# Second router in chunks inside the attention, and identity products ahead of known waits

### What does this kernel compute?

```python
shared = silu(x @ sh_up_w + sh_up_b) @ sh_down_w + sh_down_b
logits = xf @ gate_w.T
scores = softmax(logits, axis=-1)
topk_w, topk_i = top_k(scores, 2)
topk_w = topk_w / (topk_w.sum(-1, keepdims=True) + 1e-20)
comb = (one_hot(topk_i, 8) * topk_w[..., None]).sum(axis=1)
h = silu(einsum('nd,edh->neh', xf, up_w) + up_b)
ye = einsum('neh,ehd->ned', h, down_w) + down_b
y = einsum('ned,ne->nd', ye, comb)
return y + shared
```

### What does the change do?

A new class `ChunkRouter` routes 400 tokens (4 batches) at a time. Three chunks are routed within the second attention: a job "RL" makes the logits of one batch (tokens as the stationary side), VectorE and ScalarE take the stages of the chunk between the heads of a later pair, a job "RG" turns the gates, SyncE stores them. The last chunk is routed among the steps of the first expert chunk. The separate router block is gone; loads and splits of the expert weights lie within the first expert chunk, two low parts on GpSimd, the others on VectorE. Also, at the stage changes, `keep_busy` multiplies the 128x128 identity with itself a given number of times into a bank that is not in use.

```diff
+def keep_busy(pe, t, bank, n):
+    for _ in range(n):
+        pe.matmul(bank[:, 0:P], t.ident[:], t.ident[:], start=True, stop=True)
...
 def side_jobs1(batch, h, odd, pair):
...
+    if h == 15 and 2 * pair + older < B - BPC:
+        jobs.append(("RL", older, ()))
+    if odd and h == 1 and routed_chunk(pair - 1) is not None:
+        jobs.append(("RG", batch - 4, ()))
...
 # attention0
+        BUSY_AHEAD = {"XT": 24, "ranks": 8}
...
+                        if name == "tail" and 2 * pair + j.batch == B - 1 and j.kind in BUSY_AHEAD:
+                            keep_busy(pe, t, s_ps[0], BUSY_AHEAD[j.kind])
                         job(name, pair, j)
...
 # experts0
+            keep_busy(pe, t, h_ps[0], 30)
             turn(0)
+            keep_busy(pe, t, h_ps[0], 18)
             for s in range(STEPS + LAG_Y):
...
+            keep_busy(pe, t, h_ps[0], 12)
...
 # attention1
+        BUSY_AHEAD, BUSY_AHEAD_XC = {"OP": 6, "XT": 12}, {0: 28, CLOSED_FIRST: 20}
+        SPLIT_AT, ROUTE_AT = 12, (1, 4, 6, 8, 10, 12, 14)
...
+                elif j.kind == "RL":
+                    turned_in = plan.latest(name, pair, j, "XT")
+                    pe.wait_ge(job_dve, plan.count(turned_in, "dve"))
+                    ins = route.logits(pe, b, bank[0:S, 0:E])
+                elif j.kind == "RG":
+                    ins = route.turn_gates(pe, b // BPC, bank)
...
+                    if local == 0 and h in ROUTE_AT and (c := routed_chunk(pair - 1)) is not None:
+                        if h == ROUTE_AT[0]:
+                            dve.wait_ge(job_dve, plan.count(plan.latest(name, pair, (0, 0), "RL"), "dve"))
+                            route.less_maximum(dve, c, route.logit[:])
+                        else:
+                            route.stage(dve, c, ROUTE_AT.index(h))
...
 # ChunkRouter
+    def logits(self, pe, b, out):
+        for d in range(DC):
+            ins = three_pass(pe, out, [x[:, d, b * S:(b + 1) * S] for x in self.t.xT],
+                             [w[:, d, :] for w in self.t.router_w[1]], d == 0, d == DC - 1)
+        return ins
...
 # experts1
-            def _(pe):
-                router.logits(pe)
-                router.turn_logits(pe)
-                router.turn_gates(pe, range(NTC))
...
+            load(0)
+            load(1)
+            sp.dma_start(b2[:], dram["L1_ffn_down_b"]).then_inc(b2_in, 16)
+            sp.dma_start(gatesT[:, 0:LAST * TC], dram["gates"][:, 0:LAST * TC]).then_inc(gatesT_in, 16)
+            load_gates(0)
...
+                    if name == "first":
+                        if k == 0 and i + 2 < NE and i + 2 not in ON_POOL:
+                            low_of(i + 2)
+                        route_last(s)
...
+                    if name == "first" and at in LOGITS_AT:
+                        j = LOGITS_AT.index(at)
+                        route.logits(pe, BPC * LAST + j, o_ps[0:S, j * E:(j + 1) * E]).then_inc(logits_done, 1)
+                    if name == "first" and at == TURN_AT:
+                        route.turn_gates(pe, 0, o_ps).then_inc(gates_turned, 1)
...
+            keep_busy(pe, t, y_ps[1][0], 14)
             walk(pe, part)
```

More of the change, by code:

```diff
@@ L298, in __init__, with side_jobs0 @@
         self.pair, self.kind, self.batch, self.args, self.step = pair, kind, batch, args, step
-def side_jobs0(batch, h, odd):
+def side_jobs0(batch, h, odd, pair):
     nxt, prev, older = batch + 1, batch - 1, batch - 2
@@ L329, in side_jobs0, with side_jobs1 @@
     return jobs
-def side_jobs1(batch, h, odd):
+def side_jobs1(batch, h, odd, pair):
     after, nxt, prev, older = batch + 2, batch + 1, batch - 1, batch - 2
@@ L349, in side_jobs1, with routed_chunk @@
         jobs.append(("OP", prev, ()))
-    return jobs
+    if h == 15 and 2 * pair + older < B - BPC:
+        jobs.append(("RL", older, ()))
+    if odd and h == 1 and routed_chunk(pair - 1) is not None:
+        jobs.append(("RG", batch - 4, ()))
+    return jobs
+def routed_chunk(pair):
+    return pair // 2 - 1 if pair % 2 == 0 and 2 <= pair < PAIRS else None
 class Plan:
@@ L373, in _listed @@
                 for local in range(self.tail if pair == PAIRS else 2) for h in range(H)
-                for j in side_jobs(local, h, local == 1) if 0 <= 2 * pair + j[1] < B]
+                for j in side_jobs(local, h, local == 1, pair) if 0 <= 2 * pair + j[1] < B]
     def of(self, name, pair, where=None):
@@ L1253, in attention1 @@
         inputs.use_bank(s_ps[SCORE_BANKS - 1])
+        route = ChunkRouter(nc, ctx, t, sem, "ra_")
+        gatesT = sb("gatesT", [E, (NTC - 1) * TC])
+        gates_out = sem("gates_stored")
         w_low = inputs.w_low
@@ L1411, in part @@
                     return
+                if (c := routed_chunk(pair - 2)) is not None:
+                    turn = plan.latest(name, pair, (0, 0), "RG")
+                    sp.wait_ge(job_dve, plan.count(turn, "dve"))
+                    sp.dma_start(dram["gates"][:, c * TC:(c + 1) * TC], gatesT[:, c * TC:(c + 1) * TC])\
+                        .then_inc(gates_out, 16)
                 if name == "tail":
+                    sp.wait_ge(gates_out, 16 * (NTC - 1))
                     return
@@ L1520, in part @@
                 for j in plan.of(name, pair) if name == "prologue" else ():
+                    if j.kind == "XC" and j.batch in BUSY_AHEAD_XC:
+                        keep_busy(pe, t, s_ps[0], BUSY_AHEAD_XC[j.batch])
                     job(name, pair, j)
@@ L1687, in part @@
                         act.copy(o_sums[:], o_ps[:, 0:OC1 * S]).then_inc(o_copied, 1)
+                    if (local, h) == (0, 2) and (c := routed_chunk(pair - 1)) is not None:
+                        route.exponents(act, c)
                     if h == 9 and p is not None:
@@ L1722, in read @@
                     dve.wait_ge(job_act, plan.count(j, "act"))
-                if j.kind == "K":
+                if j.kind == "RL":
+                    wait(dve, route.asked, b // BPC)
+                    ins = dve.tensor_copy(route.logit[:, b % BPC, :], bank[0:S, 0:E])
+                elif j.kind == "RG":
+                    c = b // BPC
+                    ins = dve.tensor_copy(gatesT[:, c * TC:(c + 1) * TC], bank[0:E, 0:TC])
+                elif j.kind == "K":
                     (c,) = j.args
@@ L1811, in _, with __init__ @@
             walk(dve, part)
-class Router:
-    LAST = 8
-    def __init__(self, nc, ctx, t, dram, layer, banks):
+class ChunkRouter:
+    LINKS, LAST = 11, 6
+    def __init__(self, nc, ctx, t, sem, n):
         def sb(name, shape, dt=F32):
             return ctx.enter_context(nc.sbuf_tensor(n + name, shape, dt))
[L1826 to L1917, removed]
@@ new lines, in __init__ @@
+        self.t = t
+        self.logit = sb("logit", [S, BPC, E])
+        self.prob, self.top, self.index = sb("prob", [S, BPC, E]), sb("top8", [S, BPC, E]), sb("index", [S, BPC, E], U32)
+        self.one, self.inv = sb("one_per_token", [S, BPC]), sb("inverse", [S, BPC])
+        self.index_f = sb("index_f", [S, BPC, 2])
+        self.hit = [sb(f"hit{k}", [S, BPC, E]) for k in range(2)]
+        self.gates = sb("gates", [S, BPC, E])
+        self.asked, self.chain, self.exp_done, self.ready = (
+            sem("route_asked"), sem("route_chain"), sem("route_exp"), sem("gates_ready"))
@@ L1919, in per_token @@
     @staticmethod
     def per_token(x, m):
[L1921 to L1936, removed]
-            self.link(dve, dve.tensor_tensor(mix[:, :, 0:3], lang[:, :, 0:3], lang[:, :, 1:4], ALU.add))
-            self.link(dve, dve.tensor_copy(mix[:, :, 3:4], lang[:, :, 3:4]))
-        if k == 2:
-            if L0:
-                for e in range(0, E, 4):
-                    ins = dve.scalar_tensor_tensor(out=logit[:, :, e:e + 4], in0=mix[:], scalar=0.1,
-                                                   in1=logit[:, :, e:e + 4], op0=ALU.mult, op1=ALU.add)
-                self.link(dve, ins)
-            self.softmax_start(dve, prob[:], logit[:, :, 0:E], E)
@@ new lines, in per_token, with turn_gates @@
+        return x[:, :, None].to_broadcast([S, BPC, m])
+    def logits(self, pe, b, out):
[3 more added lines that the diff above has]
+        return ins
+    def turn_gates(self, pe, n, bank):
+        pe.wait_ge(self.ready, n + 1)
+        for j in range(BPC):
+            ins = pe.transpose(bank[0:E, j * S:(j + 1) * S], self.gates[:, j, :], self.t.ident[0:S, 0:S])
+        return ins
@@ new lines, in less_maximum, with exponents, link @@
+    def less_maximum(self, dve, n, logit):
+        self.link(dve, dve.tensor_reduce(self.one[:], logit, AX.X, ALU.max), n, 1)
+        dve.tensor_tensor(self.prob[:], logit, self.per_token(self.one, E), ALU.subtract).then_inc(self.asked, 1)
+    def exponents(self, act, n):
+        act.wait_ge(self.asked, n + 1)
+        act.activation(self.prob[:], self.prob[:], ACT.Exp).then_inc(self.exp_done, 1)
+    def link(self, dve, ins, n, k):
+        ins.then_inc(self.chain, 1)
```

(155 more changed lines are left out.)

63 lines of the change are left out of this document (6 added, 57 removed).

### What does the profiler show before the change?

One profiled execution on the slowest core, in us unless ns is written; L12 is line 12 of the kernel. 1 busy time (PEld: TensorE's weight loads), 2 busy tenths in 40 slices (PEclk: granted clock), 3 DMA queues, 4 the chain that ended last, 5 costly groups with the idle time before them and its releaser, 6 DMA issues. The chain is left out here.

```text
span 1566.4 us, 33909 instructions
## 1 busy us (share of the span) xinstructions
PE 1403.7 (90%) x12036; PEld 1262.7 (81%) x12036; DVE 978.7 (62%) x2334; ACT 903.0 (58%) x2315; POOL 498.5 (32%) x531
## 2 busy tenths in 40 slices
PE   1899999999999999994499999859999999559998
PEld 0678888888888888873499999858888888459997
DVE  5555666666666666664345544358888788466665
ACT  3355555555555555541489888558888788332222
POOL 4112322222222222233466666353333332210000
PEclk9999999999999999996699999979999999879999
DMA  5211111011111111000676776179888886231100
GB/s 168 98 37 37 41 35 38 20 42 43 43 43 43 42 43 43 1 12 8 240 264 220 236 245 225 56 150 185 154 156 160 149 151 115 80 127 43 53 12 22
DMA packets 100331, 151.85 MB, mean 97 GB/s; under 512 B 25942, under 2 KB 86942, under 8 KB 99878
## 3 DMA queue, kind: packets, MB, share of 16 engines
q1 hardware_dynamic: 94662, 142.40, 34.1%
q0 software_dynamic: 4096, 6.57, 1.6%
q10 hardware_dynamic: 1408, 0.72, 0.2%
HBM read 124.24 MB, written 41.91 MB: 106 GB/s over the span
## 5 line engine op out<-in xcount | busy, mean ns | idle before, releaser
L1007 ACT ACTIVATE a_probs<-a_ps_scores,a_minus_max 100x361 f32<-100x361 f32 x256 | 144.0, 563 | 186.4 <-DVE a_minus_max L1070 186.4
L1070 DVE TENSOR_REDUCE a_minus_max<-a_ps_scores 100x2 f32<-100x722 f32 x128 | 116.3, 909 | 106.8 <-PE a_ps_scores L885 105.9
L1626 ACT ACTIVATE a_probs<-a_ps_scores,a_minus_max 100x361 f32<-100x361 f32 x256 | 147.8, 578 | 30.9 <-DVE a_minus_max L1705 30.4
L1077 DVE COPY a_probsT<-a_ps_probsT 121x600 f32<-121x600 f32 x128 | 100.2, 783 | 94.7 <-PE a_ps_probsT L894 92.8
L1705 DVE TENSOR_REDUCE a_minus_max<-a_ps_scores 100x1 f32<-100x361 f32 x256 | 134.1, 527 | 38.3 <-PE a_ps_scores L1490 37.9
L894 PE MATMUL a_ps_probsT<-identity,a_probs 100*121 100x100 f32 x768 | 131.0, 280 | 0.9 <-DVE a_probsT L1077 0.8
L894 PEld LDWEIGHTS a_ps_probsT<-identity,a_probs 100*121 100x121 f32 x768 | 106.7, 184 | 24.9 <-issue 17.2
L103 PE MATMUL a_ps_ring<-a_ctxT_hi,a_wk_hi 128*128 128x362 f32 x320 | 119.5, 373 | 7.9 <-PEq L91 5.6
L1499 PE MATMUL a_ps_probsT<-identity,a_probs 100*121 100x100 f32 x768 | 121.2, 267 | 1.8 <-DVE a_probsT L1711 0.8
L1499 PEld LDWEIGHTS a_ps_probsT<-identity,a_probs 100*121 100x121 f32 x768 | 116.4, 187 | 5.7 <-issue 3.8
L103 PE MATMUL a_ps_ring<-a_wv_hi,a_ctxT_hi 128*121 128x512 f32 (+1 forms) x288 | 113.8, 395 | 0.0
(11 more groups left out here) (378 smaller groups left out, 4585.0 us busy)
## 6 DMA issues: line engine op xcount, KB each, us to landing
e_w_raw<-in_moe_w_dram SPq DMA_DIRECT2D x80, 512.0 KB, 6.4
a_keys_stacked<-keys_scratch SPq DMA_DIRECT2D x96, 181.0 KB
moe_x_scratch<-in_ctxT_dram SPq DMA_DIRECT2D x16, 1008.0 KB
a_ctx_raw<-in_ctxT_dram SPq DMA_DIRECT2D x33, 361.0 KB, 3.2
e_gate<-gates_scratch SPq DMA_DIRECT2D x4, 1600.0 KB, 7.1
keys_scratch<-a_kT_hi SPq DMA_DIRECT2D x16, 362.0 KB, 8.1
keys_scratch<-a_kT_lo SPq DMA_DIRECT2D x16, 362.0 KB, 8.9
e_x_rows<-moe_x_scratch SPq DMA_DIRECT2D x20, 256.0 KB, 2.8
```

The lines of the kernel that those rows point to most:

```text
L1007: act.activation(probs[h % 4][:, 0:SC], s_ps[h % 2][0:S, 0:SC], ACT.Exp, bias=minus_max[:, h % 4:h % 4 + 1], accum_out=row_sum[:, local, h ...
L1070: dve.tensor_reduce(minus_max[:, h % 4:h % 4 + 2], s_both[0:S, :, 0:SC], AX.X, ALU.max, negate=True).then_inc(neg_max, 1)
L1077: dve.tensor_copy(pT[h // 2 % 2][:], t_both[0:KR, :, 0:KT * S].rearrange("k a (t s) -> k a t s", s=S))\
L1626: act.activation(probs[h % 4][:, 0:SC], s_ps[score_bank(local, h)][0:S, 0:SC], ACT.Exp, bias=minus_max[:, h % 4:h % 4 + 1], accum_out=row_ ...
```

### What were the times without the change?

| | before |
|---|---|
| median of 3 runs | 1565.95 us (1565.86 to 1569.59) |
| profiled execution | 1568.1 us, span 1566.4 us |
| mean granted TensorE clock | 0.956 |
| TensorE (PE) busy | 1403.7 us, 90% |
| VectorE (DVE) busy | 978.7 us, 62% |
| ScalarE (ACT) busy | 903.0 us, 58% |
| GpSimd (POOL) busy | 498.5 us, 32% |

### What did the forecast say?

The prediction took nearly everything behind the last stage change as TensorE-bound, so TensorE's router stretch there sets the end directly. Its terms, -26 +10 +5 -5, sum to -16 us: 1550 us, range 1538 to 1560.

### What happened to the run time?

Run time stayed within half a per cent, down by 0.17%.

| | before | after |
|---|---|---|
| median of 20 runs | 1566.84 us (1564.04 to 1570.52) | 1563.93 us (1560.57 to 1572.04) |
| ratio, 95% interval | | 0.9983 (0.9975 to 0.9992) |
| span of the profiled execution | 1566.4 us | 1562.3 us |
| mean granted TensorE clock | 0.956 | 0.979 |

The account below looks back on a forecast made before the run.

Parts of the forecast that it names:

- The stage change, -26: Last stage change: with the router moved away, the first expert matmul starts near 1363, not 1389.23, gaining 26 us.
- The second attention, +10: Second attention: moved logit matmuls, three sets of gate transposes and stalls behind VectorE's longer queue cost 10 us.
- The first chunk, +5: First expert chunk: 2.2 us of logits, weight splits on VectorE and a wait for the first gates cost 5 us.
- The clock, -5: Stage starts: identity products keep TensorE busy where its clock had been at half, gaining 5 us.

### Why was the prediction wrong?

The sum was -26 us at the last stage change, +10 in the second attention, +5 in the first expert chunk and -5 for the clock, -16 in all. Measured, the medians differ by 2.9 us and the spans of the two traces by 4.1. Of the 12 us by which the traces fall short of the sum, the first chunk holds 7.2 and the clock about 5.

**The main cause of the small gain.** The change took 26.75 us out between the attention's last transposes and the first expert product (34.58 to 7.83 us in the two traces). The first expert chunk then took 62.86 us instead of 50.67 and gave back 12.19 of them; the second attention, which now holds three quarters of the router, gave back another 8.23 from its first scores to its last transposes. The identity products gave nothing to set against this: with all of them left out of the changed kernel the ratio to the kernel before was 0.9975 (0.9962 to 0.9988), with them 0.9983 (0.9975 to 0.9992).

**The stage change, -26: right.** The first expert product was forecast some 8 us behind the last transposes, by the first weights' landing, half a cast and half a low part, and came 7.83 us behind them (7.28 us in the kernel without the identity products).

**The second attention, +10: right in size.** The router there is 84 more TensorE products, 7.2 us more of busy time and 2.5 us more of idle time between its first and last reciprocal, 9.7 us together; its tail got 1.5 us shorter. No run left the router out of the attention, so this split is read from the two traces and not tested.

**The first chunk, +5: the step that failed, mis-sized at 12.19.** Logits, weight splits on VectorE and a wait for the first gates were counted; TensorE had no such wait for the gates. Not counted was that TensorE now starts before the second expert's weights are ready. It waited 2.2 us for their low part on GpSimd, and soon after its granted clock fell to 1.2 GHz for 10.2 us. TensorE was busy for 8.9 of them, which loses 4.5 us where the chunk's start had lost 1.8 before. That the clock hung on this wait was shown with the third expert's weights loaded ahead of the gates, which alone left the chunk at 62.30 us and the half clock at 10.2 us: with the wait filled with products as well, the clock stayed at 2.4 GHz and the chunk took 59.03 us, although the filling delayed the work behind it by 1.5 us. The rest of the 12.19 us is 3.8 us of other idle time (1.3 for the first split of hidden rows, 2.5 behind VectorE) and 2.7 us of logits and gate turns, read from the two traces; 0.8 us stay open. GpSimd took 2.34 us for that low part, where VectorE takes 1.22 us for one of the same size and stood idle; no run tried it there. The wait for the third weights behind 1.6 MB of gates, which looked like the culprit, was worth 1.28 us of TensorE and gained nothing measurable in the chunk, whether the load or the cast was moved.

The Trainium skill says, in "TensorE: Matmul & The Clock Gate", section "What's actually happening", that the throttled state is the default and that activity releases it. The traces agree: 0.50 in the ten microseconds in which the first experts start before the change, and 1.00 throughout the chunk once its wait was filled.

**The clock, -5: failed, about zero.** The identity products were to give back the half clock at several stage starts. Ahead of the first experts' hidden products they ended 2.50 us too early and the first tile ran at the old 0.41 us a product; ahead of the second attention's first closing transposes they ended 4.60 us too early, and the products behind ran at half clock too. Ahead of the second experts they outlasted the wait, by 0.55 us against the kernel without them, and the chunk gave about as much back (62.86 us with them, 63.38 without). Where they fitted, in the second attention's tail, they ended 0.89 and 0.54 us ahead of the waits' ends, the clock stayed at 2.4 GHz, and the tail was 1.6 us shorter. And what is gained ahead of the second attention's first scores meets a wait for the stacked queries that varies by itself: from the first key product to the first scores it took 33.8 us and 38.1 us in two kernels with the same code there.

The Trainium skill says, in "DMA: Bandwidth & Descriptors", section "Issuing engines are not separate DMA queues", that transfers issued by different engines run on the same 16 DMA engines and interleave. The trace of after agrees: the queries that ScalarE issued from 1031.19 landed in a median of 11.3 us beside the keys that SyncE issued from 1029.79; before, issued 6 us behind the keys, in 6.2 us.

### What carries over to other kernels?

When work is taken out ahead of a busy stage, ask what that stage finds when it starts early: here a weight part that was long ready before came 2.2 us late, and the clock behind that wait cost more than the wait. Products that keep TensorE busy are worth their place only where the trace shows them ending with the wait, and where nothing but TensorE sets the end behind it. A stretch on its own can be compared when timed rounds cannot separate two kernels: the first chunk's length differed by 1.2 us among the traces of four kernels, their medians by 3.1.

### What did the runs show of the hardware?

- In five traces a wait of 1.60 to 2.85 us in the first chunk was followed by 1.2 GHz for 6.6 to 13.5 us, though TensorE had work for nearly all of that time; at the start of the chunk before the change, behind 4.22 us of waiting, 1.2 GHz lasted 3.6 us (1389.23 to about 1392.8).
- 18 identity products of 128 x 128 stand as 36 matmuls in the trace, and took 4.26 us at full clock, 0.24 us each call.
- The transfers ahead of the second attention's first scores took from 33.1 to 38.2 us in eight traces, in no order with what the kernels changed.
